# A depthwise 7x7 convolution on TensorE, moved from block-diagonal 128x128 matrices to sixteen 32x32 array tiles

### What is the reference?

```python
filters = einsum('bcn,bnk->bck', query, softmax(key))      # (b, 512, 7, 7)
filters = conv1(relu(layernorm(conv0(filters))))           # two 512x512 products
out = conv_general_dilated(x.reshape(1, b*c, h, w), filters.reshape(b*c, 1, 7, 7),
                           padding=3, feature_group_count=b*c)   # depthwise
x = x + out                                                # then layer 1: attention over x
```

### Which lines change?

- Taps are copied densely: for each channel the Toeplitz blocks stand side by side as 32x32 matrices (a tile of TW is 128 partitions x 384 per group), one copy of VectorE for a pack instead of eight. There are no zero blocks, so GpSimd's clearing of TW goes.
- A matmul is 32x32 in the array: the partitions of a channel group g choose its rows, the place grp of the output its columns. Four times as many matmuls (and weight loads) run, 288 for a pack instead of 72, interleaved over the sixteen places; those of the last g lag four steps.
- A unit (four channels, one g) fills 128 columns of one bank; the ring has seven banks instead of four, and 128 columns of each are used.
- Rows of taps shrink from 16 to 12 elements (SROW), so a transfer of taps has three quarters of its bytes in as many pieces; the ring of tap slots grows from three to four.
- Channels stand in another order in the stored convolution, so it is fetched back in longer contiguous pieces; the additions and statistics on VectorE are put at other packs.

```diff
-SROW = 16
+SROW = 12
-TOEP = FB * 2 * EB * P
+TOEP = FB * 2 * ROWS * SH
-X_RING, R_RING, T_RING, Y_RING, B_RING = 3, 3, 3, 2, 4
+X_RING, R_RING, T_RING, Y_RING, B_RING = 3, 4, 3, 2, 7
+STAGGER = 4
...
-            return bass.AP(YD, (t * P + p0 * PC) * HW + g * SH * PIX,
-                           [[P * PIX, (p1 - p0) * PACK], [GC * SH * PIX, SV], [1, SH * PIX]])
+            return bass.AP(YD, (t * P + p0 * PC + g * PACK) * HW, [[PC * HW, p1 - p0], [HW, PACK], [1, HW]])
...
-                pool.memset(TW[:, :].bitcast(F32), 0.0).then_inc(tw_zeroed, 1)
...
-                        act.activation(YS[:, s, at], bank[k % B_RING][:, at], ACT.Copy,
-                                       scale=SCM[:, n:n + 1]).then_inc(ys_ready, 1)
+                        act.activation(YS[:, s, at], bank[u % B_RING][:, 0:PIX], ACT.Copy,
+                                       scale=SCM[:, u:u + 1]).then_inc(ys_ready, 1)
...
-                    for g in range(GC):
-                        v.tensor_copy(
-                            bass.AP(TW, g * PHASES * tp + d % T_RING * DUO * TOEP + g * SH,
-                                    [[tp, PHASES], [TOEP, DUO], [2 * EB * P, FB], [GC * SH, 2 * ROWS], [1, SH]]),
-                            bass.AP(RAW, g * PHASES * rp + (k % R_RING * PACK + n * DUO) * RROW,
-                                    [[rp, PHASES], [RROW, DUO], [SH, FB], [SROW, 2 * ROWS], [1, SH]])
-                        ).then_inc(toep_ready, 1)
+                    v.tensor_copy(
+                        bass.AP(TW, k % T_RING * PACK * TOEP, [[ARENA, P], [TOEP // 2, 2 * PACK], [ROWS * SH, FB], [SH, ROWS], [1, SH]]),
+                        bass.AP(RAW, k % R_RING * PACK * RROW, [[rp, P], [RROW // 2, 2 * PACK], [SH, FB], [SROW, ROWS], [1, SH]])
+                    ).then_inc(toep_ready, 1)
...
+                steps = [(f, e, wl, xl) for f in (1, 0, 2) for e in range(EB) for wl, xl in ((0, 0), (0, 1), (1, 0))]
...
+                    for grp in range(PACK):
+                        o = bass.AP(bank[(k * GC + g) % B_RING], grp * PHASES * CHUNK + b0, [[CHUNK, PHASES], [AH, AV], [1, nb]])
+                        at = (k % T_RING * PACK + grp) * TOEP + ((wl * FB + FB - 1 - f) * ROWS + (EB - 1 - e) * SV) * SH
+                        lhs = bass.AP(TW, g * PHASES * ARENA + at, [[ARENA, PHASES], [1, PHASES]])
+                        at = (k % X_RING * PACK + grp) * XROW + e * AH + xl * XPART + b0 + f - 1
+                        rhs = bass.AP(XS, g * PHASES * XS_SIZE + at, [[XS_SIZE, PHASES], [AH, AV], [1, nb]])
+                        mm = pe.matmul(o, lhs, rhs, start=(step == 0), stop=(step == len(steps) - 1))
...
+                    for step in range(len(steps)):
+                        for g in range(GC - 1):
+                            if step == 0:
+                                unit_waits(k, g)
+                            unit_step(k, g, step)
+                        late = (k, step - STAGGER) if step >= STAGGER else (k - 1, step - STAGGER + len(steps))
+                        if late[0] >= 0:
+                            if late[1] == 0:
+                                unit_waits(late[0], GC - 1)
+                            unit_step(late[0], GC - 1, late[1])
```

More of the change, by code:

```diff
@@ L52 @@
 PPT = P // PC
-DUO = 2
-DUOS = PACKS * PACK // DUO
+UNITS = PACKS * GC
 NT = HW // P
 EB, FB = 2, 3
-SROW = 16
+SROW = 12
 ROWS = EB * SV
@@ L64 @@
 NROW = PHASES * XROW
-TOEP = FB * 2 * EB * P
+TOEP = FB * 2 * ROWS * SH
+ARENA = 8320
 ADDS = SH
@@ L82 @@
 AHEAD = 3
-ADD_AT, MEASURE_AT, MEAN_AT, SPREAD_AT, VAR_AT, SCALE_AT = 9, 13, 15, 19, 21, 24
+ADD_AT, MEAN_AT, SPREAD_AT, ROOT_AT = 4, 2 * PPT, 2 * PPT + 1, 2 * PPT + 2
 HIGHS_AT = {2 * PPT + 3 + m: (m,) for m in range(CHUNKS)} | {
     3 * PPT + 4 + m: (CHUNKS + 2 * m, CHUNKS + 2 * m + 1) for m in range(CHUNKS // 2)}
-DPT = PPT * PACK // DUO
 FR_STORE_AT = (4, 6, 13)
@@ L104, in scales, with tile_at @@
     return before + (CT if i == 0 else 1) + t + 1
-def tile_at(d, position):
-    t, n = divmod(d - position, DPT)
-    return t - 1 if n == 0 and t > 0 else None
+def tile_at(k, position):
+    t, n = divmod(k - position, PPT)
+    return t if n == 0 and t >= 0 else None
 def qkv_bank(nt):
@@ L181, in conv_attention_program @@
         RAW = sb("RAW", [P, R_RING * PACK * RROW], F16)
-        TW = sb("TW", [P, T_RING * DUO * TOEP], F16)
+        TW = sb("TW", [P, ARENA], F16)
         YS = sb("YS", [P, Y_RING, CHUNK], F32)
@@ L209, in conv_attention_program @@
         tail = max(4 * NT * KK, NR * 4 * QKV)
-        assert tail + 4 * CHUNK <= T_RING * DUO * TOEP and Y_RING == 2 and NR == 4
+        assert T_RING * PACK * TOEP <= ARENA and tail + 4 * CHUNK <= ARENA and Y_RING == 2 and NR == 4
         XN = [YS[:, 0, :], YS[:, 1, :],
@@ L315, in conv_attention_program @@
         zero_stored, nd_stored = sem("zero_stored"), sem("nd_stored")
-        tw_zeroed = sem("tw_zeroed")
         sc_in, sc_pe, sc_ready = (sem(n) for n in ("sc_in", "sc_pe", "sc_ready"))
@@ L323, in conv_attention_program @@
         toep_ready = sem("toep_ready")
-        duo_done = sem("duo_done")
+        unit_done = sem("unit_done")
         ys_ready = sem("ys_ready")
@@ L401, in y_in_place @@
         def y_in_place(p0, p1, g):
-            return bass.AP(YN, (p0 * PC + g) * HW, [[GC * HW, (p1 - p0) * PACK], [HW // SV, SV], [1, HW // SV]])
+            return bass.AP(YN, (p0 * PC + g) * HW, [[GC * HW, (p1 - p0) * PACK], [1, HW]])
         def y_stored(t, p0, p1, g):
-            return bass.AP(YD, (t * P + p0 * PC) * HW + g * SH * PIX,
-                           [[P * PIX, (p1 - p0) * PACK], [GC * SH * PIX, SV], [1, SH * PIX]])
+            return bass.AP(YD, (t * P + p0 * PC + g * PACK) * HW, [[PC * HW, p1 - p0], [HW, PACK], [1, HW]])
         def uses(ring, k):
@@ L493, in fetch_x @@
                     if k >= X_RING:
-                        sp.wait_ge(duo_done, i * DUOS + (k - X_RING + 1) * PACK // DUO)
+                        sp.wait_ge(unit_done, i * UNITS + (k - X_RING + 1) * GC)
                     sp.dma_start(bass.AP(XS, k % X_RING * PACK * XROW, [[XS_SIZE, P], [XROW, PACK], [1, XROW]]),
@@ L501, in fetch_filters @@
                     if k >= R_RING:
-                        sp.wait_ge(toep_ready, (i * DUOS + (k - R_RING + 1) * PACK // DUO) * GC)
+                        sp.wait_ge(toep_ready, i * PACKS + k - R_RING + 1)
                     for v in range(SH // 2 if k == 0 else SH):
@@ L707, in image @@
             def image(i, more):
-                pool.wait_ge(filters_done, (i + 1) * NT)
-                apart(pool)
-                pool.wait_ge(mx_in, i * 3 + 3)
-                pool.memset(TW[:, :].bitcast(F32), 0.0).then_inc(tw_zeroed, 1)
                 pool.wait_ge(w1_split, i + 1)
@@ L883, in image @@
                     c, s = i * PACKS + k, k % Y_RING
-                    act.wait_ge(duo_done, (c + 1) * PACK // DUO)
                     if c >= Y_RING:
                         act.wait_ge(y_out[s], (c // Y_RING) * 16)
-                    for grp in range(PACK):
-                        at, n = slice(grp * PIX, (grp + 1) * PIX), k * PACK + grp
-                        act.activation(YS[:, s, at], bank[k % B_RING][:, at], ACT.Copy,
-                                       scale=SCM[:, n:n + 1]).then_inc(ys_ready, 1)
-                    act.wait_ge(ys_ready, (c + 1) * PACK)
-                    act.dma_start(bass.AP(YD, k * PC * HW, [[PIX, P], [P * PIX, PACK], [1, PIX]]),
-                                  YS[:, s, :].rearrange("p (g n) -> p g n", g=PACK)).then_inc(y_out[s], 16)
+                    for g in range(GC):
+                        at, u = slice(g * PIX, (g + 1) * PIX), k * GC + g
+                        act.wait_ge(unit_done, i * UNITS + u + 1)
+                        act.activation(YS[:, s, at], bank[u % B_RING][:, 0:PIX], ACT.Copy,
+                                       scale=SCM[:, u:u + 1]).then_inc(ys_ready, 1)
+                    act.wait_ge(ys_ready, (c + 1) * GC)
+                    act.dma_start(bass.AP(YD, k * PC * HW, [[PIX, P], [P * PIX, GC], [1, PIX]]),
+                                  YS[:, s, :].rearrange("p (g n) -> p g n", g=GC)).then_inc(y_out[s], 16)
                     t, q = divmod(k, PPT)
@@ L900, in image @@
                         fetch_y(CT - 1, 0, PPT - 2)
-                    if t >= 2 and q == (VAR_AT - DPT) // 2 - 1:
-                        root(t - 2, 1)
+                    if tile_at(k, ROOT_AT) is not None:
+                        root(tile_at(k, ROOT_AT), 1)
                     for m in HIGHS_AT.get(k, ()):
@@ L961, in _ @@
             v.wait_ge(pool_const, POOL_CONST)
[L963 to L966, removed]
+            ch.after(v.tensor_reduce(QM[:, :].rearrange("p (n g) -> p n g", g=GC),
+                                     ID[:, :].rearrange("p (n j g) -> p n g j", g=GC, j=PACK), AX.X, ALU.add))
+            ch.after(v.tensor_reduce(MC4, ID[:, :].rearrange("p (n j g) -> p j n g", g=GC, j=PACK), AX.XY, ALU.add))
```

(72 more changed lines are left out.)

### What did one profiled run look like?

One profiled execution on the slowest core, in us unless ns is written; L12 is line 12 of the kernel. 1 busy time (PEld: TensorE's weight loads), 2 busy tenths in 40 slices (PEclk: granted clock), 3 DMA queues, 4 the chain that ended last, 5 costly groups with the idle time before them and its releaser, 6 DMA issues.

```text
span 939.1 us, 19942 instructions; the slowest of 8 cores (912.1 to 939.1 us)
## 1 busy us (share of the span) xinstructions
PE 629.5 (67%) x8044; PEld 520.0 (55%) x8044; DVE 648.2 (69%) x1279; ACT 387.6 (41%) x825; POOL 270.6 (29%) x237
## 2 busy tenths in 40 slices
PE   0243857595867753399988673985775657069988
PEld 0243857585866652266634573985775656036653
DVE  4767645365979697769778744664959879775457
ACT  1785421111222436376688641111123334376630
POOL 2656410000031337432367201000004342743210
PEclk9957778798989997689989796898999988579999
DMA  8984029999886923886059993999895763000017
GB/s 260 321 302 176 2 52 240 256 240 283 226 229 154 261 77 93 312 267 228 1 174 300 339 307 95 240 274 255 253 254 139 205 187 103 21 1 1 1 66 292
DMA packets 144219, 175.76 MB, mean 187 GB/s; under 512 B 9472, under 2 KB 120576, under 8 KB 139520
## 3 DMA queue, kind: packets, MB, share of 16 engines
q1 hardware_dynamic: 101312, 140.94, 50.3%
q10 hardware_dynamic: 42816, 33.56, 12.8%
HBM read 101.19 MB, written 73.27 MB: 186 GB/s over the span
## 4 chain that ended last, share of the span: by engine, by line
PE 31%; DVE 28%; DMA 19%; ACT 9%; issue 6%; SPq 4%; POOL 2%; ACTq 1%; DVEq 0%; POOLq 0%
PE bank L1555 12%; DVE TW L1222 11%; DMA RAW<-filters 10%; PE bank L1528 7%; DVE ST L1078 4%; SPq L504 4%; PE bank L1601 3%; DVE X L1233 3%; PE bank L1452 3%; DVE N L1038 3%; ACT N L798 3%; PE bank L1471 2%; ACT N L775 2%; DMA XS<-normalized 2%; DMA out<-RAW 2%
## 5 line engine op out<-in xcount | busy, mean ns | idle before, releaser
L1528 PE MATMUL bank<-XS,TW 128*128 128x120 f16 (+1 forms) x4608 | 295.3, 230 | 129.4 <-DVE TW L1222 80.7
L1528 PEld LDWEIGHTS bank<-XS,TW 128*128 128x128 f16 x4608 | 285.7, 104 | 138.7 <-DMA XS<-normalized 54.6
L1222 DVE COPY TW<-RAW 32x768 f16<-32x768 f16 x512 | 208.1, 406 | 107.3 <-DMA RAW<-filters 80.5
L890 ACT ACTIVATE YS<-bank,SCM 128x128 f32<-128x128 f32 x256 | 72.9, 367 | 285.8 <-PE bank L1528 153.7
L634 POOL TENSOR_SCALAR N<-X,NRM 128x512 f32<-128x512 f32 x48 | 67.2, 1406 | 333.6 <-DVEq L1022 287.1
L1555 PE MATMUL bank<-N 128*128 128x384 f16 x768 | 144.3, 342 | 5.1 <-DVE N L1047 3.8
L1555 PEld LDWEIGHTS bank<-N 128*128 128x128 f16 x768 | 78.2, 102 | 54.9 <-issue 11.7
L775 ACT ACTIVATE N<-X,NRM 128x512 f16<-128x512 f32 x64 | 80.8, 1305 | 45.1 <-issue 33.5
L1078 DVE BATCH_NORM_STATS2 ST<-X 128x6 f32<-128x512 f32 x128 | 80.9, 680 | 13.9 <-POOL X L664 8.1
L1233 DVE TENSOR_TENSOR X<-X,YN 128x1024 f32<-128x1024 f32 x30 | 63.1, 2125 | 17.3 <-DMA YN<-convolved 16.6
L1601 PE MATMUL bank<-YN,XS 128*128 128x512 f32 x128 | 62.2, 627 | 9.6 <-DVE RAW L1348 3.9
(11 more groups left out here) (134 smaller groups left out, 874.0 us busy)
## 6 DMA issues: line engine op xcount, KB each, us to landing
RAW<-filters SPq DMA_DIRECT2D x252, 128.0 KB, 5.1
XS<-normalized SPq DMA_DIRECT2D x64, 288.0 KB, 6.5
X<-x SPq DMA_DIRECT2D x16, 1024.0 KB, 18.4
convolved<-YS ACTq DMA_DIRECT2D x64, 256.0 KB, 6.2
YN<-convolved ACTq DMA_DIRECT2D x24, 512.0 KB
normalized<-N SPq DMA_DIRECT2D x4, 2304.0 KB, 9.3
normalized<-N SPq DMA_DIRECT2D x8, 1152.0 KB, 15.0
layer<-X SPq DMA_DIRECT2D x4, 2048.0 KB, 16.3
```

The lines of the kernel that those rows point to most:

```text
L890: act.activation(YS[:, s, at], bank[k % B_RING][:, at], ACT.Copy, scale=SCM[:, n:n + 1]).then_inc(ys_ready, 1)
L1222: v.tensor_copy(bass.AP(TW, g * PHASES * tp + d % T_RING * DUO * TOEP + g * SH, [[tp, PHASES], [TOEP, DUO], [2 * EB * P, FB], [GC * SH, 2 ...
L1528: mm = pe.matmul(o, lhs, rhs, start=(n == 0 and wl == 0 and xl == 0), stop=(n == len(blocks) - 1 and wl == 1))
```

### What were the times without the change?

| | |
|---|---|
| median of 3 runs | 946.81 us |
| span of the profiled execution, slowest core | 939.1 us |
| PE busy | 629.5 us (67%) |
| DVE busy | 648.2 us (69%) |
| ACT busy | 387.6 us (41%) |
| POOL busy | 270.6 us (29%) |
| first and last matmul of the convolution, image 0 and 1 | 146.4 us to some 346 us, some 588 us to 789.4 us |
| spans of the 8 cores | 912.1 to 939.1 us |
| mean granted TensorE clock | 0.868 on that core |

### What was predicted before the run?

The prediction took DMA to bound the convolutions once VectorE's copies fell away: 4.8 us a pack, 153 us for 32 packs, 160 us with start and gaps. Saving 40 us twice gave 947 - 80 = 867 us, range 815 to 945 us.

### What happened to the run time?

Slower: a run takes 24.7% more time than it did.

The kernel takes 1174.07 us (median of 4 runs, 1167.38 to 1179.58) against 943.34 us before (median of 4): a ratio of 1.2468 with a 95% interval of 1.237 to 1.2566, slower by a quarter. Some executions of a kernel run a few per cent longer while the cores of one die show a lower granted clock; the ratio leaves such executions out, and so does the time of the experiment with one product, whose other two executions (937.51 and 955.5 us) were of that kind.

The account below looks back on a forecast made before the run.

Parts of the forecast that it names:

- That holds if tiles overlap.: TensorE in the convolutions: 288 loads and matmuls fit into a pack's 4.8 us, 17 ns each, provided tiles overlap.
- the 4.8 us of a pack: DMA in the convolutions: 1.21 MB a pack at 254 GB/s takes 4.8 us, 153 us for 32 packs.
- The sum: Whole kernel: each of two convolutions falls from 200 to 160 us, so 947 - 80 = 867 us.
- slow case: TensorE: each pair holds the engine, a pack takes 9.2 us, a convolution 295 us, kernel about 1137 us; slower had chance 0.20.
- The figure of 4 ns: TensorE: issuing one more tile costs about 4 ns, so 288 matmuls stay far below DMA's 4.8 us a pack.
- the 17 ns that were needed: TensorE in the convolutions: time available for each load and matmul if 288 fit into a pack's 4.8 us.
- the copies of taps fall away as a limit: VectorE in the convolutions: 104 us of copies an image become 32 of at most 0.81 us, 26 us; some 78 us leave.
- 160 us a convolution: DMA as remaining limit: 153 us for 32 packs, with the start and some gaps 160 us an image.
- the 254 GB/s of the first 50 us before: DMA rate early in the old convolution, at share 0.99, taken for the new convolutions' 1.21 MB a pack.
- 80 were forecast: Whole kernel's gain: 40 us less in each of the two convolutions.
- 867 us: Whole kernel's forecast time, 947 - 80 us, with 815 to 945 us to hold it 8 times in 10.

Follow-up runs that it names:

- the experiment with one product: Changed kernel with only the product of the high parts computed, 96 pairs a pack, all transfers, copies and evictions kept: 918.66 us.

### Why was the prediction wrong?

The main cause: TensorE waits for its own instructions. The change makes four times as many matmuls and weight loads, 18432 of each instead of 4608. They are brought by DMA in blocks of 16 KB, 256 instructions, and one block came every 3.3 us at the quickest and every 4.4 us on average (317 us by 72 blocks), while TensorE worked one off in 1.5 us. Each of the 142 blocks that moved within the two convolutions was followed by the next burst of 128 matmuls 1.1 to 1.6 us after it landed (once 2.1 us), and between the bursts TensorE stood still. A convolution became as long as its instructions take to arrive: 317 us instead of 207, and 313 instead of 202. With half of the columns in each matmul and the same instructions the kernel still took 1160.64 us; with the same columns in two thirds of the instructions it took 1018.17 us. So the time goes with the number of instructions, not with the columns in them.

- **The step that failed: "That holds if tiles overlap."** The forecast made the overlap of tiles the only condition for 288 loads and matmuls to fit into the 4.8 us of a pack. They do overlap: 128 pairs take 1.5 us, 12 ns a pair, so 288 would take 3.4 us, even at the lower level of the clock (granted 0.50, that is 1.2 GHz; it had been 0.91 in the convolution before). The sum had no term for bringing instructions. At 128 pairs in 3.3 to 4.4 us a pack is 7.4 to 9.9 us, where 4.8 us were forecast.
- **A part of the term could have been read beforehand.** The profile of the kernel before has the instruction queue: 63 transfers, 1.03 MB, for the 8044 matmuls and 8044 loads of TensorE. That gives 16 KB and 256 instructions a block; then each block was worth 7.4 us of matmuls, and these had no wait for "issue". After the change each block is worth 1.5 us. What that profile could not show is how fast blocks come when nothing hides them. The Trainium skill, Runtime: NRT & Kernel Launch ("Instruction fetch mechanics"), describes just this refill in 16 KiB blocks of 256 instructions and calls the crossing of a block "mostly hidden". The trace agrees with the block, and not with "mostly hidden": in the middle of the first convolution 2.1 to 3.1 us of each period of 3.6 to 4.7 us were not hidden.
- **The way to be wrong was named, with another mechanism.** The forecast's slow case had a pair hold the engine for 32 ns, and 1137 us. The average came out near it, 34 ns (317 us by 9216 pairs), and so did the time, but that is luck: the engine isn't held. It is idle for nearly two thirds of the time, and half of the columns taken off it gave back 1.1%. The slow case had a chance of 0.20, and the arrival of instructions was no part of it.
- **The figure of 4 ns.** The Trainium skill, TensorE: Matmul & The Clock Gate ("Part 3: Packing small matmuls — row/col tiling"), puts one more tile at about 4 ns. Here a pair, a load and a matmul with its own weights, took 11 to 13 ns in a burst at a granted clock of 0.50, above that figure and below the 17 ns that were needed. The conclusion drawn from it failed since it speaks of the engine, not of the arrival of its instructions.
- **VectorE: right.** The forecast had the copies of taps fall away as a limit. A copy takes 0.62 us (at most 0.81 forecast), 20 us an image; VectorE now waits for the matmuls.
- **DMA: next in line as forecast, but mis-sized.** The forecast had DMA as the limit that is left, at 4.8 us a pack and 160 us a convolution. With two of the three products left out, so that 24 blocks of instructions do for a convolution, the DMA engines are busy for 0.92 and 0.88 of the two convolutions, and these take 186 and 171 us, 5.8 and 5.3 us a pack: DMA moved 215 and 223 GB/s where the forecast took the 254 GB/s of the first 50 us before. Against the kernel before the convolutions' bytes fell by an eighth, the engines' time by less: 0.83 x 208 = 173 us and 0.92 x 186 = 171 us in the first, 0.79 x 202 = 160 us and 0.88 x 171 = 150 us in the second. A packet of taps took 36 ns (768 bytes) where it had taken 46 ns (1024 bytes), medians of the first convolution, so the smaller pieces alone don't explain it; whether queues hinder each other was not tried, and the cause stays open.
- **What DMA left to gain.** That kernel took 918.66 us, against 937.55 us of the kernel before beside it: 19 us less, one execution of each, where 80 were forecast. Its two convolutions were 52 us shorter than before, but what follows them grew: from the last matmul of a convolution to layer 1's first attention product (float32) 60 and 58 us passed, where it had been 47 and 48. The forecast had no term for that either, and even with most of the stall gone 867 us was not reached.

### What carries over to other kernels?

When a change splits work into more and smaller instructions, count the instructions of each engine and set the time of a block of 256 against the time in which one arrives, here 3.3 to 4.4 us: on TensorE that is 26 to 34 ns for each matmul with its load, with 60 columns as with 128. A wait put down to "issue" that comes back after the same count of instructions, with the instruction queue's packets in the gaps, is this. What gave time back was fewer and larger instructions, not less work in each: with two products in one matmul the kernel took 1018.17 us instead of 1174.07, though that was still more than the 937.55 us of the kernel before.

### What did the runs show of the hardware?

- TensorE's instructions come in blocks of 16 KB, 256 at a time. The transfers of its queue go with the number of its matmuls and loads: 63 for 16088 (62.8 x 256), 75 for 19160 (74.8), 123 for 31448 (122.8), 171 for 43736 (170.8).
- The blocks come one at a time: in the convolution one is on record as moving from 1.05 us after the start of a burst at the earliest, for 0.9 to 1.4 us mostly, and the next burst starts 1.1 to 1.6 us after it landed (once 2.1 us). With the DMA engines otherwise idle that made 3.6 us a block. Where other transfers moved it was mostly longer, at the most 8.7 us of idle time, with the DMA engines full; with most taps not fetched the kernel took 36 us less.
- At most two blocks seem to lie ready: the longest stretch without a gap was 245 pairs in 3.06 us.
- The granted clock stayed at 0.50, the level of 1.2 GHz, through the convolutions, in which TensorE worked for 1.5 us and stood still for 2 to 3 us in turn; it had been 0.91 before the change. The slower columns were not what held them: halving the columns shortened the first by 3 us of 317. Whether blocks come sooner at the higher level no run shows.
- A semaphore increment as an instruction of its own on TensorE's queue went with up to some 147 ns (36 in a gap of some 5.3 us), as much as twelve of the small matmuls with their loads.
